# Attention and convolution on eight cores: the product with the reciprocals moves from VectorE to GpSimd

## The edit

GpSimd does the product of subunit t in the second step of subunit t + 2, after its own low part of that step; it waits for the spread reciprocals, and for an even t also until the old `onorm` has been split. It waits for its own product to be finished before it goes on. VectorE's product in the third step is gone. The products of the last two subunits get a semaphore of their own, so that `o_norm` counts GpSimd's alone.

```diff
@@ -200,8 +200,8 @@
         av_made, o_kept = sem("av_made"), sem("o_kept")
         sums_turned, rec_done = sem("sums_turned"), sem("rec_done")
         rec_stored, rec_spread = sem("rec_stored"), sem("rec_spread")
-        late_sums, late_rec_wide, late_rec_spread = (
-            sem(n) for n in ("late_sums", "late_rec_wide", "late_rec_spread"))
+        late_sums, late_rec_wide, late_rec_spread, late_norm = (
+            sem(n) for n in ("late_sums", "late_rec_wide", "late_rec_spread", "late_norm"))
         o_norm, o_hi, o_lo = sem("o_norm"), sem("o_hi"), sem("o_lo")
         op_made, x1_done = sem("op_made"), sem("x1_done")
         y_zeroed = sem("y_zeroed")
@@ -458,6 +458,20 @@
                 pool.wait_ge(hi_done, n)
                 pool.tensor_tensor(dst_lo, src, dst_hi.bitcast(F32), ALU.subtract).then_inc(lo_done, 1)
 
+            def normalise(t):
+                rows = slice((t % 2) * 64, (t % 2) * 64 + 64)
+                pool.wait_ge(low_pool, (t + 2) * STEPS + 2)
+                pool.wait_ge(rec_spread, (t + 1) * 16)
+                if t == 0:
+
+                    pool.wait_ge(last_lo, 1)
+                if t % 2 == 0 and t >= 2:
+                    pool.wait_ge(o_hi, t // 2)
+                    pool.wait_ge(o_lo, t // 2)
+                pool.tensor_tensor(onorm[rows, :], osum[0:64, t % 2, :], rbc[0:64, t % 2, :], ALU.mult
+                                   ).then_inc(o_norm, 1)
+                pool.wait_ge(o_norm, t + 1)
+
             centre(n1, 0, centred)
             inverse_deviation(n1, 0)
             centred_low(n1, 0, centred)
@@ -505,6 +519,8 @@
                     pool.wait_ge(ring_made, made["queries", PAIRS + p])
                     pool.wait_ge(wo_loaded, 16)
                     split(*query_weights(p), wo_raw[:, p, :].rearrange("p (t n) -> p t n", t=CT), wo_hi, wo_lo, p + 1)
+                if step[1] == 1 and step[0] >= 2:
+                    normalise(step[0] - 2)
                 if step in GVAR_AT:
                     inverse_deviation(n2, GVAR_AT[step])
                 if step in CENTRE_AT:
@@ -634,10 +650,10 @@
                     for c, j in PIXELS_HIGH_AT.get((s, k), ()):
                         centred_high(n2, c, (j,))
 
-            act.wait_ge(o_norm, SUBS - 1)
+            act.wait_ge(late_norm, 1)
             hi(late_slot(oth, 0), onorm_late[:, 0:BLK], o_hi)
             keep_outputs(SUBS - 1)
-            act.wait_ge(o_norm, SUBS)
+            act.wait_ge(late_norm, 2)
             hi(late_slot(oth, 1), onorm_late[:, BLK:HALF], o_hi)
 
             for c in range(2, CT):
@@ -868,7 +884,7 @@
             def late_denominators(i):
                 pe.wait_ge(o_kept, BROKEN + i + 1)
                 if i == 1:
-                    pe.wait_ge(o_norm, SUBS - 1)
+                    pe.wait_ge(late_norm, 1)
                 for t in range(QT):
                     mm = pe.matmul(sums_bank[:, t, 0:1], osum[:, i, t * P:(t + 1) * P], ident[:, KD:KD + 1],
                                    start=True, stop=True)
@@ -1167,7 +1183,7 @@
                     mm = dve.tensor_tensor(onorm_late[a * KD:(a + 1) * KD, i * BLK:(i + 1) * BLK],
                                            osum[0:KD, i, a * BLK:(a + 1) * BLK], rec_bank[i][:, a * BLK:(a + 1) * BLK],
                                            ALU.mult)
-                mm.then_inc(o_norm, 1)
+                mm.then_inc(late_norm, 1)
 
             def late_low(i):
                 dve.wait_ge(o_hi, UNITS + i)
@@ -1201,19 +1217,6 @@
                         dve.wait_ge(o_hi, u + 1)
                         dve.tensor_tensor(unit_slot(otl, u), onorm[:], unit_slot(oth, u).bitcast(F32), ALU.subtract
                                           ).then_inc(o_lo, 1)
-                    if k == 2 and 2 <= s < SUBS:
-
-                        t = s - 2
-                        rows = slice((t % 2) * 64, (t % 2) * 64 + 64)
-                        dve.wait_ge(rec_spread, (t + 1) * 16)
-                        if t == 0:
-
-                            dve.wait_ge(last_lo, 1)
-                        if t % 2 == 0 and t >= 2:
-                            dve.wait_ge(o_hi, t // 2)
-                            dve.wait_ge(o_lo, t // 2)
-                        dve.tensor_tensor(onorm[rows, :], osum[0:64, t % 2, :], rbc[0:64, t % 2, :], ALU.mult
-                                          ).then_inc(o_norm, 1)
                     if (s, k) == (SUBS - 1, 2):
                         late_reciprocal(0)
                     if (s, k) == (SUBS, 0):
```

## The computation

```python
x = x + _L0_conv_ref(_gn(x), query_proj, key_proj, value_proj, out_proj)
x = x + _L1_conv_ref(_gn(x), first_factor, core_tensor, last_factor, bias)

# layer 0: attention, 8 heads of 64, one key and one value for all heads
q = jnp.einsum('bnd,hkd->bnhk', rx, query_proj)
k = jnp.einsum('bmd,dk->bmk', rx, key_proj)
attn = jax.nn.softmax(jnp.einsum('bnhk,bmk->bnhm', q, k), axis=-1)
v = jnp.einsum('bmd,dv->bmv', rx, value_proj)
o = jnp.einsum('bnhm,bmv->bnhv', attn, v)
result = jnp.einsum('bnhv,dhv->bnd', o, out_proj)
# layer 1: a 3x3 convolution whose weight is given as three factors
weight = jnp.einsum('pqhw,op,qi->oihw', core_tensor, last_factor, first_factor)
```

## The kernel as it stood

| what | before |
| --- | --- |
| median of 3 runs | 297.04 us |
| profiled execution, its own time | 295.92 us |
| profiled span, slowest core (core 5) | 294.1 us |
| TensorE matmul busy | 280.0 us (95%) |
| VectorE busy | 217.0 us (74%) |
| ScalarE busy | 170.9 us (58%) |
| GpSimd busy | 134.4 us (46%) |
| granted TensorE clock, core 5 | 0.982 |

### One profiled run, no edit

One profiled execution on the slowest core, in us unless ns is written; L12 is line 12 of the kernel. 1 busy time (PEld: TensorE's weight loads), 2 busy tenths in 40 slices (PEclk: granted clock), 3 DMA queues, 4 the chain that ended last, 5 costly groups with the idle time before them and its releaser, 6 DMA issues.

```text
span 294.1 us, 3671 instructions; the slowest of 8 cores (290.5 to 294.1 us)
## 1 busy us (share of the span) xinstructions
PE 280.0 (95%) x1225; PEld 229.0 (78%) x1225; DVE 217.0 (74%) x359; ACT 170.9 (58%) x208; POOL 134.4 (46%) x122
## 2 busy tenths in 40 slices
PE   7699999999999999899989989999999999989994
PEld 5577867878887788788878878888888788767894
DVE  1788899897957868985987798689666949585053
ACT  1485576777767667685766767575454885124001
POOL 5394367674435445442835453372324596031001
PEclk9759999999999999999999999999999999999999
DMA  6980220033131005013210500231000010000034
GB/s 173 300 285 0 48 63 0 3 90 43 14 98 30 18 3 124 5 17 78 49 20 2 125 1 21 52 74 18 2 1 18 1 21 1 0 0 2 0 143 145
DMA packets 14371, 15.35 MB, mean 52 GB/s; under 512 B 7952, under 2 KB 8976, under 8 KB 14224
## 3 DMA queue, kind: packets, MB, share of 16 engines
q1 hardware_dynamic: 14080, 14.85, 20.6%
q10 hardware_dynamic: 272, 0.26, 0.3%
HBM read 7.41 MB, written 2.13 MB: 32 GB/s over the span
## 4 chain that ended last, share of the span: by engine, by line
PE 80%; DVE 11%; DMA 4%; issue 3%; ACT 1%; SPq 0%; DVEq 0%; ACTq 0%
PE ring L746 9%; PE ob L783 8%; PE st L757 8%; PE ob L779 8%; PE st L764 8%; PE ob L780 8%; PE ring L277 4%; PE ring L278 4%; PE ring L279 4%; DVE pl L1015 4%; DMA x<-x 3%; DVE nmax L1090 3%; PE st L277 1%; PE st L1000 1%; DMA sumt<-osum 1%
## 5 line engine op out<-in xcount | busy, mean ns | idle before, releaser
L492 POOL TENSOR_TENSOR pl<-pf,ph 128x512 fp32r<-128x512 f32 x64 | 86.5, 1351 | 104.2 <-ACT ph L622 103.9
L1090 DVE TENSOR_REDUCE nmax<-ring 128x1 f32<-128x512 f32 x120 | 80.1, 682 | 17.8 <-PE ring L746 16.7
L622 ACT ACTIVATE ph<-st 128x1024 fp32r<-128x1024 f32 x64 | 65.7, 1027 | 41.7 <-PE ob L783 41.7
L619 ACT ACTIVATE pf<-st 128x1024 f32<-128x1024 f32 x64 | 65.8, 1028 | 16.6 <-PE st L764 12.6
L1015 DVE TENSOR_TENSOR pl<-pf,ph 128x512 fp32r<-128x512 f32 x64 | 62.3, 975 | 0.9 <-ACT ph L622 0.5
L746 PE MATMUL ring<-ka,qa 128*128 128x512 f32 x120 | 49.0, 411 | 3.8 <-DVE nmax L1090 3.8
L757 PE MATMUL st<-qa,ka 128*128 128x512 f32 x128 | 51.0, 399 | 0.0
L764 PE MATMUL st<-qb,kb 65*128 65x512 f32 x128 | 50.9, 397 | 0.0
L783 PE MATMUL ob<-pl,v 128*128 128x512 f32 x128 | 50.4, 394 | 0.5 <-DVE pl L1015 0.5
L779 PE MATMUL ob<-ph,v 128*128 128x512 f32 x128 | 50.6, 395 | 0.0
L780 PE MATMUL ob<-ph,v 128*128 128x512 f32 x128 | 50.2, 392 | 0.0
(11 more groups left out here) (198 smaller groups left out, 378.5 us busy)
## 6 DMA issues: line engine op xcount, KB each, us to landing
qa<-qs SPq DMA_DIRECT2D x28, 128.0 KB, 2.3
x<-x SPq DMA_DIRECT2D x4, 512.0 KB, 7.3
qb<-qs SPq DMA_DIRECT2D x14, 128.0 KB, 2.4
rbc<-bounce SPq DMA_DIRECT2D x14, 128.0 KB, 3.2
out<-x SPq DMA_DIRECT2D x7, 256.0 KB, 2.2
wo_raw<-out_w SPq DMA_DIRECT2D x1, 1024.0 KB, 15.6
pf<-query_w SPq DMA_DIRECT2D x1, 768.0 KB, 12.9
core_raw<-core_w SPq DMA_DIRECT2D x1, 576.0 KB, 13.4
```

The costliest lines, as they stand in the source:

```text
L492: pool.tensor_tensor(pl[:, g % 2, cols], pf[:, g % 2, cols], ph[:, g % 2, cols].bitcast(F32), ALU.subtract).then_inc(low_pool, 1)
L619: act.activation(pf[:, g % 2, :], scores, ACT.Exp).then_inc(exp_full, 1)
L622: act.activation(ph[:, g % 2, :], scores, ACT.Exp).then_inc(exp_hi, 1)
L1090: dve.tensor_reduce(nmax2[:, t, j:j + 1], ring_bank(item), AX.X, ALU.max, negate=True).then_inc(max_read, 1)
```

## Expected

TensorE, busy 95% of the span, was taken to bound the kernel where the change acts. 3 x 0.65 + 0.4 = 2.3 us off 297.0 gave 294.7 us, 8 times in 10 between 293.4 and 296.9.

## Timing with the edit

Run time went down by 1.0%.

The changed kernel takes 293.89 us (median of 6 runs, 292.71 to 294.96) beside 296.64 us for the kernel before on the same chip (6 runs): ratio 0.9897, 95% interval 0.9862 to 0.9932, so 2.75 us less. The profiled execution took 292.71 us, with a span of 290.9 us on its slowest core, core 4.

A forecast was written before the change was run, and what follows sets the result against it.

The forecast's parts named there:

- three waits of TensorE: Even subunits in the middle: TensorE's waits of about 0.7 us for row maxima go, counted as 3 x 0.65 us.
- the stretching: VectorE's product at 119.55 us was said to take 1.56 us, stretched beside GpSimd's low part at 119.14.
- the forecast's ceiling: Between 60 and 252 us, sparing VectorE was worth at most 3.6 us, TensorE's waits for maxima and spreads.
- Low part beside GpSimd: VectorE's low part, starting at about 119.5 us without the product, may take 1.4 us instead of 0.68 beside GpSimd.
- The wait for the spreads: TensorE's 0.4 us wait for the spreads of the second normalisation goes, since a product stands ahead of them.
- GpSimd's delay: GpSimd's delay of about 1.4 us should stay hidden, its low parts being used a step or more later.
- The strongest other way: GpSimd's late low part makes TensorE wait about 0.5 us in each of 7 even subunits: about 300.5 us; slower 0.08.

## Review

### Why the prediction was right, and where its sum was off

The forecast was 294.7 us, 2.3 us less than before, from three waits of TensorE at 0.65 us and one of 0.4 us; the kernel took 293.89 us, 2.75 us less than the 296.64 us beside it.

**The main cause.** In subunits 6, 8 and 10 VectorE's product stood, stretched to 1.56 us, in front of row maxima that TensorE waited for. Without it each of the three is about 1.02 us shorter (12.33 to 11.29 us in the first of them, between the joins of the maxima that mark each subunit), 3.1 us in all. With only these three products on GpSimd and 11 left on VectorE the three subunits were as short, 11.29 us, and the kernel took 293.84 us, so what VectorE was spared elsewhere shows no gain.

**What made the product costly.** The place needed two things together: the product in the chain, and GpSimd late with its low parts because it splits output weights in these subunits (it does so in subunit 12 too, but the time from there to the next was 16.80 us in every run). The forecast named the stretching, but not that ending it was enough to end the waits. With every product left on VectorE and only GpSimd's splits moved three steps, some 8 us, later, the low part ahead took 0.77 us for 1.38 and the product 0.68 for 1.56, the subunits took 11.17 us, and the kernel 293.59 us. In subunit 4, which has no splits, the product stood at the same place, and the interval was 11.17 us all the same (on the four cores where the row of sums wasn't late). With the product left on VectorE but moved behind two of the maxima, GpSimd's low part held VectorE's up (1.78 us for 0.68), and only 0.6 of the 1.0 us was gained: 294.41 us.

**The mis-sized term.** Each wait was put at 0.65 us and was worth 1.02. The idle time of the wait is not its whole price. TensorE in the kernel before, at the wait in subunit 6:

```profile
121.28 0.39 PE L764 MATMUL st<-qb,kb 65*128 65x512 f32 x1
122.44 0.63 PE L746 MATMUL ring<-ka,qa 128*128 128x512 f32 x1 [0.76 <-DVE nmax L1090]
122.90 0.39 PE L779 MATMUL ob<-ph,v 128*128 128x512 f32 x1
```

Neighbouring matmuls of 0.39 to 0.40 us start 0.23 us apart, each overlapping the one before it. Here the starts lie 1.16 and 0.46 us apart, so 0.76 us of idle time cost 0.93 + 0.23 = 1.16 us. That is what moving the splits won back (12.32 to 11.17 us); the changed kernel lost 0.13 us of it again, where VectorE's next low part ran beside the GpSimd one that the product had delayed, took 1.78 us, and held the last maximum up. For the same reason the forecast's ceiling, 3.6 us as the sum of the idle times, was no ceiling.

**Low part beside GpSimd.** It was put at up to 1.4 us; it took 0.68, since GpSimd's product itself had to wait for VectorE's subtraction of the old one, so VectorE was under way first. This was not foreseen, and it mattered: with the product out of the way and the low part at 1.78 us, a subunit won 0.6 us, as told above.

**The wait for the spreads.** Its 0.4 us went, as forecast, but was given back: from the last join of maxima to the end the kernel takes 64.08 us for 64.11 before. The forecast held GpSimd's delay to be hidden everywhere. With the last of the 14 products back on VectorE this stretch took 63.69 us: GpSimd, busy in the last subunit with the next layer's pixels too, came late with its subtractions and held up VectorE's, for which TensorE waited 0.2 to 0.3 us; with that product back this wait is gone. A smaller return stands in subunit 4, 11.41 us for 11.17 undisturbed before, where VectorE's low part ran beside GpSimd's product and took 1.72 us. So 3.1 - 0.2 and nothing at the end, 2.9 us, beside the measured 2.75. That the forecast gain came within 0.5 us owes something to luck: the three waits were put too low by 1.1 us together, and 0.6 us of returns were left out.

**The strongest other way**, GpSimd so late that TensorE waits in every even subunit (300.5 us), didn't come, but in the three subunits it was near. The forecast took GpSimd's low parts to be used a step or more later. In subunit 6 the one behind the product ended at 121.77 us, and the matmul that uses it is this one:

```profile
122.13 0.40 PE L799 MATMUL ob<-pl,v 128*128 128x512 f32 x1
```

So 0.36 us were left, where before the change it was 3.49 us; ScalarE did wait 1.09 us for that low part. TensorE shows no wait for GpSimd's low parts on any of the eight cores, but the delay was hidden by a third of a microsecond, not by a step.

### What to carry to other kernels

When an off-loaded operation sat in a chain that another engine waits for, look first at what stretched it: its length at this place (1.56 us) beside its shortest (0.68 us) says that something did, the other engine's timeline says what, and moving that engine's slack work away may bring as much as moving the operation (1.15 and 1.02 us for each of the places here). Price a removed wait of TensorE by the interval between repeated marks, not by its idle time alone (1.16 us for 0.76 here). Before calling a delay hidden, read how long before its use the delayed result is ready: 3.49 us shrank to 0.36. Count the places where an engine's order lets its work be late, the last round above all: there the moved operation gave 0.4 us back.

### What the runs showed of the hardware

Which of VectorE and GpSimd starts first decides who is slow. A subtraction of 128x512 on VectorE that starts beside a running GpSimd subtraction took 0.77 to 1.78 us, by how much of GpSimd's was left, and ended about 0.5 us after it, and so did the product (in the kernel before: GpSimd's ended at 119.14 + 1.44 = 120.58 us, VectorE's product at 119.55 + 1.56 = 121.11 us); started first it took 0.68 us, and GpSimd's, behind two such operations, took up to 2.24 us for 1.30. The reductions of the maxima, whose input is in PSUM, kept their 0.68 us (mean 682 ns before and 683 after).

The Trainium skill, in SBUF — State Buffer, section "Who interferes with whom", says that a `tensor_tensor` with both inputs in SBUF contends with GpSimd's reads, that a `tensor_reduce` never does on trn2, and that "Issue order, not op shape, decides who blocks." The traces agree on the first and the last, with the numbers above; the long reductions here read PSUM, so they don't test what it says of `tensor_reduce`. The Trainium skill's Perfetto Trace Analysis, section "Optimizing Scalar/DVE Operations", warns that off-loading between these two engines might not help, since they share an SBUF read port; here it did, by 2.75 us, because three of the 14 operations were in a chain and GpSimd had to start second there.
